# A graph layer: edges ranked in one pass, and 25 groups' last normalisation on GpSimd

**Profile.** One profiled execution on the slowest core, in us unless ns is written; L12 is line 12 of the kernel. 1 busy time (PEld: TensorE's weight loads), 2 busy tenths in 40 slices (PEclk: granted clock), 3 DMA queues, 4 the chain that ended last, 5 costly groups with the idle time before them and its releaser, 6 DMA issues.

```text
span 1808.0 us, 26484 instructions
## 1 busy us (share of the span) xinstructions
PE 1664.2 (92%) x7089; PEld 914.1 (51%) x7089; DVE 1734.6 (96%) x6037; ACT 1501.0 (83%) x3187; POOL 806.8 (45%) x818
## 2 busy tenths in 40 slices
PE   5889999999989879999999999999999999999994
PEld 3444455455454435545555554555556655545542
DVE  7999999999999969999999999999999999999984
ACT  3668777787787858889899999999999988988892
POOL 0024776212212177637747774777733101333324
PEclk8989999999999979999999999999999999999997
DMA  5011211111121365435444543444432211111100
GB/s 129 24 41 51 60 55 48 57 55 60 56 58 37 58 233 150 126 101 151 134 114 119 149 134 91 121 118 119 113 100 77 70 44 44 44 37 44 43 18 23
DMA packets 158027, 149.43 MB, mean 83 GB/s; under 512 B 60849, under 2 KB 115196, under 8 KB 157750
## 3 DMA queue, kind: packets, MB, share of 16 engines
q1 hardware_dynamic: 130550, 104.89, 20.0%
q0 software_dynamic: 25744, 42.19, 9.0%
q10 hardware_dynamic: 1584, 0.66, 0.1%
HBM read 92.06 MB, written 56.05 MB: 82 GB/s over the span
## 4 chain that ended last, share of the span: by engine, by line
DVE 66%; PE 20%; issue 5%; ACT 4%; DMA 3%; SPq 1%; POOL 0%; DVEq 0%; POOLq 0%
DVE EL L1262 10%; PE bank L966 9%; DVE EL L1259 8%; DVE EL L1252 7%; DVE X L1142 5%; DVE X L1132 4%; DVE stats L1132 4%; DVE S L1142 4%; DVE bank L1259 3%; DVE mv L1137 3%; DVE S L1230 3%; PE bank L953 2%; PE bank L954 2%; ACT EL L786 2%; DVE masks L1312 2%
## 5 line engine op out<-in xcount | busy, mean ns | idle before, releaser
L966 PE MATMUL bank<-EL,wT 128*128 128x512 f32 x1476 | 795.9, 633 | 48.0 <-DVE EL L1262 30.6
L786 ACT ACTIVATE EL<-EL 128x512 f32<-128x512 f32 x984 | 606.9, 635 | 43.8 <-DVE EL L1252 37.6
L779 ACT ACTIVATE EL<-bank 128x512 f32<-128x512 f32 x492 | 291.7, 598 | 126.2 <-PE bank L966 107.4
L777 ACT ACTIVATE EL<-bank,cols 128x512 f32<-128x512 f32 x492 | 333.6, 689 | 59.0 <-PE bank L966 43.2
L966 PEld LDWEIGHTS bank<-EL,wT 128*128 128x128 f32 x1476 | 235.3, 191 | 241.9 <-issue 114.6
L707 POOL DMA_INDIRECT G<-totals,meta x300 | 303.0, 1010 | 97.3 <-issue 90.5
L1262 DVE SCALAR_TENSOR_TENSOR EL<-EL,bank 128x512 f32<-128x512 f32 x492 | 325.8, 672 | 3.8 <-ACT EL L786 3.4
L1259 DVE SCALAR_TENSOR_TENSOR EL<-bank,cols,EL 128x512 f32<-128x512 f32 x369 | 270.3, 736 | 5.7 <-ACT EL L786 5.0
L680 POOL DMA_INDIRECT sorted_rows<-masks,G x100 | 99.0, 990 | 273.4 <-DVE G L1319 248.9
L721 POOL DMA_INDIRECT out<-masks,out_idx x100 | 103.0, 1030 | 263.5 <-DVE masks L1142 239.6
L1252 DVE TENSOR_SCALAR EL<-EL 128x512 f32<-128x512 f32 x492 | 203.7, 427 | 5.5 <-ACT EL L777 5.1
(11 more groups left out here) (177 smaller groups left out, 2522.8 us busy)
## 6 DMA issues: line engine op xcount, KB each, us to landing
X<-in_x SPq DMA_DIRECT2D x98, 256.0 KB
out<-S SPq DMA_DIRECT2D x98, 256.0 KB, 2.4
totals<-G SPq DMA_DIRECT2D x75, 256.0 KB
G<-sorted_src SPq DMA_DIRECT2D x1, 6400.0 KB, 19.8
row_buf<-sorted_src SPq DMA_DIRECT2D x25, 256.0 KB, 3.4
X<-totals SPq DMA_DIRECT2D x25, 256.0 KB
row_buf<-in_src SPq DMA_DIRECT2D x24, 256.0 KB, 3.3
G<-totals,meta POOLq DMA_INDIRECT x300
```

Of the source, the lines that this page charges most:

```text
L777: act.activation(EL[c], bank[:, site_bank(arg, k), :], ACT.Exp, bias=cols[:, SITE_COL[k]:SITE_COL[k] + 1]).then_inc(act_done[c], 1)
L779: act.activation(EL[c], bank[:, site_bank(arg, k), :], ACT.Exp).then_inc(act_done[c], 1)
L786: act.activation(EL[c], EL[c], ACT.Ln, bias=1.0).then_inc(act_done[c], 1)
L966: pe.matmul(bank[:, to, :], wT[:, w_at, :], EL[c], start=False, stop=True, skip_group_check=True).then_inc(pe_done[c], 1)
```

**Old kernel.**

| | before |
|---|---|
| median of 3 runs | 1808.35 us (1804.65 to 1810.73) |
| profiled execution | 1809.79 us, span 1808.0 us |
| TensorE (PE) busy | 1664.2 us, 92% |
| VectorE (DVE) busy | 1734.6 us, 96% |
| ScalarE (ACT) busy | 1501.0 us, 83% |
| GpSimd (POOL) busy | 806.8 us, 45% |
| chain of waits, by engine | DVE 66%, PE 20%, issue 5%, ACT 4%, DMA 3% |
| mean DMA rate | 83 GB/s |

**Task.**

```python
def spmm(x):                                   # in _L0_gnn_ref, three times
    msgs = edge_val[:, None] * x[edge_col]
    return jax.ops.segment_sum(msgs, edge_row, num_segments=n)
...
    x = sp(atomic_embedding)                   # _L1_gnn_ref, sp = softplus
    g = f_ij @ Wg.T
    u = sp(x @ Wi.T + bi)
    msg = sp(x[idx_j] @ Wj.T + bj) * g
    u = u + jax.ops.segment_sum(msg, idx_i, num_segments=x.shape[0])
    for k in range(res_W1.shape[0]):
        h = sp(sp(u) @ res_W1[k].T + res_b1[k])
        u = u + h @ res_W2[k].T + res_b2[k]
    u = sp(u)
    return gate * x + u @ Wv.T + bv
...
edge_index = jnp.stack([src, dst])
x = _layernorm(x + _L0_gnn_ref(x, edge_weight, src, dst, 3), axis=-1)
x = _layernorm(x + _L1_gnn_ref(x, edge_attr_64, edge_index, ...), axis=-1)
```

**Modification.** The counting pass is gone. The ranking pass starts from zero counts, and its final counts give the scan; the first position of each edge's value is then fetched by 100 gathers of one word per edge from a new table, and added to the rank. The ranking is due from 10 us on at 1.6 us a tile, where it was due from 102 us on at 3.0. The last normalisation of groups 0 to 24 is done by GpSimd; all others stay on VectorE.

```diff
     ptr_table = dram("ptr_table", (2 * P * DIG, 1), I32)
+    base_table = dram("base_table", (2 * P * DIG, 1), I32)
...
-        hist, incl, base, ptr_f = (carve(2 * DIG) for _ in range(4))
+        hist, incl, ptr_f = (carve(2 * DIG) for _ in range(3))
...
-        dst_idx, pos_idx = carve(ET, I32), carve(ET, I32)
+        src_idx, dst_idx, first_pos, pos_idx = (carve(ET, I32) for _ in range(4))
...
         def norm_at(i):
 
-            return "dve"
+            return "pool" if i < 25 else "dve"
...
-                step(norm, "norm", "tiles", ("act", "rstd 2", i))
+                step(norm, "norm", "tiles pool" if norm == "pool" else "tiles", ("act", "rstd 2", i))
...
-        PAYLOAD_DUE, PAYLOAD_LAG, WIDE_DUE, WIDE_LAG = 13, 2.0, 30, 9.0
-        HOT_LAG, RANK_DUE, RANK_LAG, MSG_DUE, MSG_LAG = 2.8, 102, 3.0, 805, 9.2
+        PAYLOAD_DUE, PAYLOAD_LAG, WIDE_DUE, WIDE_LAG = 13, 4.0, 10, 8.0
+        RANK_DUE, RANK_LAG, MSG_DUE, MSG_LAG = 10, 1.6, 805, 9.2
 
...
-                    after += [("dve", "pos", g), ("pool", "move", ("ptr", g * TPG + TPG - 1))]
+                    after += [("dve", "pos idx", g), ("pool", "move", ("ptr", g * TPG + TPG - 1))]
...
         def rank_tasks():
             for g in range(EG):
-                task("dve", "count hot", g, "hot four", g * HOT_LAG, ("dve", "count hot", g - 1) if g else ("dve", "columns out", None), ("pe", "count", g - 2) if g > 1 else None)
-                task("pe", "count", g, "count", g * HOT_LAG, ("dve", "count hot", g), ("pe", "count", g - 1) if g else None)
-            task("dve", "scan", None, "scan", EARLY, ("pe", "count", EG - 1))
-            task("pe", "offsets", None, "offsets", EARLY, ("dve", "scan", None), takes=("offsets", None))
-            task("dve", "table", None, "table", EARLY, ("pe", "offsets", None), frees=("offsets", None))
-            task("sp", "table", None, "table out", EARLY, ("dve", "table", None))
-            task("pe", "base", None, "lin", EARLY, ("dve", "table", None))
-            move_tasks("ptr", None, ("sp", "table", None), ("dve", "payload", None))
-            for g in range(EG):
-                task("dve", "row hot", g, "hot rows", RANK_DUE + g * TPG * RANK_LAG, ("sp", "rows wide", g), ("pe", "place", (g - 1) * TPG - 1) if g > 1 else None, ("dve", "row hot", g - 1) if g else ("dve", "table", None))
+                task("dve", "row hot", g, "hot rows", RANK_DUE + g * TPG * RANK_LAG, ("sp", "rows wide", g), ("pe", "place", (g - 1) * TPG - 1) if g > 1 else None, ("dve", "row hot", g - 1) if g else None)
                 for j in range(TPG):
                     t = g * TPG + j
                     task("dve", "tile hot", t, "hot one", RANK_DUE + t * RANK_LAG, ("pe", "cum", t - 2 * TPG) if t >= 2 * TPG else None,
-                         ("dve", "rank", t - 2 * TPG) if t >= 2 * TPG else None, ("dve", "tile hot", t - 1) if t else ("dve", "table", None))
-                    task("act", "cum copy", t, "copy", RANK_DUE + t * RANK_LAG, ("pe", "cum", t - 1) if t else ("pe", "base", None), ("pe", "place", t - 2) if t > 1 else None)
-                    task("pe", "cum", t, "cum", RANK_DUE + t * RANK_LAG, ("act", "cum copy", t), ("dve", "tile hot", t), frees=("counts", None) if t == ET - 1 else None)
+                         ("dve", "rank", t - 2 * TPG) if t >= 2 * TPG else None, ("dve", "tile hot", t - 1) if t else ("dve", "columns out", None))
+                    task("act", "cum copy", t, "copy", RANK_DUE + t * RANK_LAG, ("pe", "cum", t - 1) if t else None, ("pe", "place", t - 2) if t > 1 else None)
+                    task("pe", "cum", t, "cum", RANK_DUE + t * RANK_LAG, ("act", "cum copy", t), ("dve", "tile hot", t))
                     task("pe", "place", t, "place", RANK_DUE + t * RANK_LAG, ("dve", "row hot", g), ("pe", "cum", t), ("pe", "place", t - 1) if t else None, takes=("place", t))
                     task("dve", "rank", t, "rank", RANK_DUE + t * RANK_LAG, ("pe", "place", t), ("dve", "tile hot", t), ("dve", "pos", g - 1) if g else None,
                          ("dve", "rank", t - 1) if t else None, frees=("place", t))
                 task("dve", "pos", g, "pos", RANK_DUE + (g * TPG + TPG) * RANK_LAG, ("dve", "rank", g * TPG + TPG - 1))
+            task("dve", "scan", None, "scan", EARLY, ("pe", "cum", ET - 1), frees=("counts", None))
+            task("pe", "offsets", None, "offsets", EARLY, ("dve", "scan", None), takes=("offsets", None))
+            task("dve", "table", None, "table", EARLY, ("pe", "offsets", None), frees=("offsets", None))
+            task("sp", "table", None, "table out", EARLY, ("dve", "table", None))
+            move_tasks("base", None, ("sp", "table", None))
+            for g in range(EG):
+                task("dve", "pos idx", g, "var", EARLY, ("pool", "move", ("base", g * TPG + TPG - 1)), ("dve", "pos", g), ("dve", "pos idx", g - 1) if g else None)
+            move_tasks("ptr", "base", ("dve", "payload", None))
...
+            if one[1] == two[1] == "move" and (one[2][0], two[2][0]) == ("ptr", "sort"):
+                return False
...
-        TURN = {"ptr": 0, "targets": 1, 0: 2, 1: 3, 2: 4, "sources": 5}
+        TURN = {"base": 0, "ptr": 1, "targets": 2, 0: 3, 1: 4, 2: 5, "sources": 6}
...
-                    sp.dma_start(ptr_table.rearrange("(c p l) o -> p c (l o)", c=2, l=DIG), ptr_i.rearrange("p (c l) -> p c l", c=2)).then_inc(ptr_stored, 16)
+                    for to, words in ((base_table, base_i), (ptr_table, ptr_i)):
+                        sp.dma_start(to.rearrange("(c p l) o -> p c (l o)", c=2, l=DIG), words.rearrange("p (c l) -> p c l", c=2)).then_inc(ptr_stored, 16)
...
-                if what == "ptr":
+                if what == "base":
                     if t == 0:
-                        pool.wait_ge(ptr_stored, 16)
+                        pool.wait_ge(ptr_stored, 32)
                         pool.wait_ge(idx_ready, 1)
+                    pool.indirect_dma_start(first_pos[:, t:t + 1], None, base_table,
+                                            bass.IndirectOffsetOnAxis(ap=src_idx[:, t:t + 1], axis=0)).then_inc(done, 16)
+                elif what == "ptr":
+                    if t == 0:
                         pool.wait_ge(attr_loaded, 16 * (EG + 1))
                     pool.indirect_dma_start(payload_i[:, t, 2:3], None, ptr_table,
                                             bass.IndirectOffsetOnAxis(ap=dst_idx[:, t:t + 1], axis=0)).then_inc(done, 16)
...
+                if op == "norm":
+                    of, use, c = of_group(arg)
+                    Yc = y_of(use, c, of)
+                    pool.wait_ge(act_tail[c], after(ACT_TAIL, use, "rstd 2"))
+                    for j in range(TPG):
+                        last = pool.tensor_scalar(Yc[:, tile(j)], Yc[:, tile(j)], mv[c][:, 1, j, 0:1], rs[c][:, 1, j:j + 1], ALU.subtract, ALU.mult)
+                    last.then_inc(normed[c], 1)
+                elif op[0] == "move out":
...
-                    pe.wait_ge(cum_copied, ET)
+                    pe.wait_ge(scan_ready, 1)
...
-            pe.matmul(bank[:, b, :], zeros_w[:], zeros_r[:], start=True, stop=False, skip_group_check=True)
+            pe.matmul(bank[:, b, :], zeros_w[:], zeros_r[:], start=True, stop=False, skip_group_check=True).then_inc(cum_added, 1)
...
-                elif op == "count":
-                    b = bank_of["counts", None]
-                    for j in range(TPG):
-                        pe.wait_ge(onehot_ready, arg * TPG + j + 1)
-                        for c in range(2):
-                            mm = pe.matmul(bank[:, b, c * DIG:(c + 1) * DIG], oh_hi[arg % 2][j][:, c * P:(c + 1) * P], oh_lo[arg % 2][j],
-                                           start=False, stop=True, skip_group_check=True)
-                        mm.then_inc(hist_added, 1)
...
-                elif op == "base":
-                    pe.wait_ge(ptr_ready, 1)
-                    pe.matmul(bank[:, bank_of["counts", None], :], ident[:], base, start=True, stop=False, skip_group_check=True).then_inc(cum_added, 1)
...
+                    dve.tensor_copy(src_idx, e_cols[:, 0, :])
...
-                elif op == "count hot":
-                    if arg > 1:
-                        dve.wait_ge(hist_added, (arg - 1) * TPG)
-                    for j in range(TPG):
-                        tile_onehots_of(arg * TPG + j).then_inc(onehot_ready, 1)
                 elif op == "scan":
-                    dve.wait_ge(hist_added, ET)
...
-                        dve.scalar_tensor_tensor(out=base[:, w], in0=incl[:, w], scalar=offs[:, c:c + 1], in1=hist[:, w], op0=ALU.add, op1=ALU.subtract)
+                        dve.scalar_tensor_tensor(out=base_i[:, w], in0=incl[:, w], scalar=offs[:, c:c + 1], in1=hist[:, w], op0=ALU.add, op1=ALU.subtract)
...
-                    if arg < 2 * TPG:
-                        dve.wait_ge(hist_added, ET)
-                    else:
+                    if arg >= 2 * TPG:
...
```

(30 more changed lines are left out.)

**Forecast.** VectorE was taken as the bound, busy 1734.6 of 1808 us. Less 91.8 us it has 1643; roughly 70 idle makes 1713, plus 10 for TensorE and 20 for contention 1743 us, 8 in 10 between 1715 and 1785.

**Effect.** The edit saved 3.0% of the run time.

| | before | after |
|---|---|---|
| median | 1806.5 us (1804.26 to 1810.73, 4 runs) | 1752.51 us (1749.12 to 1758.23, 4 runs) |
| ratio | 1 | 0.9702, 95% interval 0.9668 to 0.9736 |
| span of the profiled execution | 1808.0 us | 1752.5 us |
| VectorE busy / idle | 1734.6 / 73.4 us | 1676.4 / 76.1 us |
| TensorE busy | 1664.2 us | 1626.5 us |

The kernel became 3.0% faster, 54 us. Idle is the span less the busy time. Of the 55.5 us between the two spans, VectorE's busy time accounts for 58.2 and its idle time for -2.7.

The account below looks back on a forecast made before the run.

Parts of the forecast that it names:

- VectorE would lose 91.8 us: On VectorE: one pass of one-hots instead of two saves 56.6 us, 100 last normalisations moved off save 35.2 us.
- VectorE's idle time would stay near 70 us: VectorE's roughly 70 us idle, mostly start, sorted-source broadcast stall and tail, stays: 1643 us of work becomes 1713 us.
- GpSimd's normalising would stretch VectorE's instructions by 20 us: GpSimd's 100 normalisations, planned at 0.9 us each, use SBUF beside VectorE and stretch its instructions by 20 of 90 us.
- TensorE would come close to its limit and cost 10 us: Early stage, TensorE 91% busy: with VectorE relieved, TensorE comes close to its own limit, adding 10 us.
- 54.6 us of matmuls were to go: TensorE loses 200 count matmuls of 273 ns, 54.6 us, leaving it 1610 us.
- The sum, 1743 us: Whole kernel: 1713 us plus 10 us for TensorE's limit and 20 us of stretched VectorE instructions; 3.6% faster.
- the two surcharges of 30 us in all: Added to 1713 us: 10 us for TensorE near its limit, 20 us for VectorE instructions stretched by GpSimd's normalisations.
- The 100 more gathers "need not hold back anything later": On GpSimd, busy 807 of 1808 us: gathers of about 1 us each delay nothing, with ranking in the first 200 us.
- The way to slower, starved chains of groups and full contention (1825 us): Dense early ranking and queued GpSimd normalisations starve six group chains, contention takes 90 us: about 1825 us; slower given 0.06.

**Why the prediction was right, and where its sizes were off.**

The prediction was 1743 us, within 1715 to 1785, and 1752.5 was measured (before: 1806.5). The main cause is the one it gave: VectorE sets the time, and instructions left it. VectorE's busy time fell by 58.2 us and its idle time rose by 2.7, and the span fell by 55.5. The test was to give VectorE the 200 one-hot instructions back with everything else unchanged: the kernel took 1790.8 us, 37 us more. With the 25 groups' normalisation put back on VectorE it took 1772.5 us, 19 us more. Together that is 56 us, the gain of 54 within the uncertainty.

- **VectorE would lose 91.8 us.** This step was mis-sized: it lost 58.2. The sum took counts times the mean duration of one instruction (286 and 280 ns for the one-hots, 352 for a normalisation). But neighbouring instructions overlap by some 0.08 us: a one-hot of 0.28 us is followed by the next after 0.195 us, so 200 of them are 39 us and not 56.6 (39.7 us of busy time came with them when they were put back). A normalisation of 352 ns is 258 ns from its start to the next instruction's, so 100 of them are 26 us and not 35.2. That makes 65 us. About 6 us came back as the instructions that stayed took longer, counted the same way; 3.7 of them are the clamps (a minimum with a constant, 128x512). With the one pass alone, and no normalisation on GpSimd, the clamps had grown by 2.8 us already, so that part is not GpSimd's, and its cause stays open. The Trainium skill, Vector Engine (DVE) Microarchitecture Reference, § 5.2, puts the fixed cost of a VectorE instruction on streams of 4-byte integers at about 75 ns after queue overlap; the trace agrees that neighbours overlap, with 0.195 us from start to start for 0.28 us of duration, and no run here measures the fixed cost by itself.
- **VectorE's idle time would stay near 70 us.** Right: 73.4 before, 76.1 after.
- **GpSimd's normalising would stretch VectorE's instructions by 20 us.** The mechanism is there, at less than half the size. Counted from start to start, 26 us of normalisations left VectorE. With them moved in the kernel before and nothing else, the engine's busy time fell by 18.1 us, so 8 us came back; beside the one pass it fell by 21.7 us, so 4 came back. The first of these kernels took 1785.8 us against 1808.3. In it a one-hot took 226 ns from start to start while GpSimd normalised and 196 ns while it did not. The Trainium skill, GPSIMD Engine Reference, § 1 Specifications, says that GpSimd shares its SBUF interfaces with VectorE and names the kinds of VectorE instruction that contend; the trace agrees that some kinds lengthen and others do not, as the statistics instructions took 195 ns either way.
- **TensorE would come close to its limit and cost 10 us.** It came close, busy 96 of 100 us from 100 to 200 and 95 from 200 to 300, but no such loss is seen: VectorE's idle time rose by 2.7 us in all. Its relief was mis-sized like VectorE's: 54.6 us of matmuls were to go, and its busy time fell by 37.7. TensorE does count a little: with the 200 count matmuls put back alone the kernel took 1763.7 us, 10 us more.
- **The sum, 1743 us.** It came within 10 us by luck. About 27 us too much was taken away (91.8 for 65), and the two surcharges of 30 us in all stand for about 9 (6 us of longer instructions, 2.7 of idle time); the two errors nearly cancelled.
- **The 100 more gathers "need not hold back anything later", as the ranking is pulled forward to the first 200 us or so.** The condition is right and the ease was wrong. The ranking took until 301 us, and the sorted rows are loaded at 749 us and not at 623. With the 100 gathers made twice the kernel took 1836.2 us, 82 us more; with the one pass, but the ranking due from 102 us at 3.0 us a tile as before, it took 1892.7 us, slower than the kernel before by 4.6%. So the early ranking is a condition of the gain: a one-pass ranking can start its gathers only when the last tile is counted (301 us here, 538 at the old pace). The normalisations on GpSimd delay the same gathers: with them back on VectorE the sorted rows were loaded at 716 us, 33 us earlier. Moving them was still worth 19 us, but it uses up slack of which the edge work has little.
- **The way to slower, starved chains of groups and full contention (1825 us),** was not seen: VectorE is busy 99.1 and 99.7 of 100 us from 100 to 200 and from 200 to 300. The way that exists was another one, the edge work arriving late.

What stays open: the one pass alone gained 35 us, while the one-hots and the matmuls that it removes were worth 37 and 10 when put back one at a time. VectorE's side adds up: with the one pass alone its busy time fell by 36.5 us and its idle time went from 73.4 to 73.8. So it is the matmuls' 10 us that are not found again. They were put back into the ranking, where TensorE is busy 95 to 96 of 100 us, and had stood before it, where TensorE was busy 76 of the first 100 us; that may be the reason, and so may the later edge work, but no run isolates either, and 12 us are at the edge of what these runs resolve.

**What to carry to other kernels.**

When an engine is full, price an instruction on it by the time from its start to the next one's start, and not by its mean duration times its count. The busy time of its line's group is no safe stand-in: for one-hots of two lines in turn it gave 56.4 us where 39 were true. When work is moved into a chain that runs beside the full engine, look at when that chain delivers and not at how busy its engine is: GpSimd was busy 57% of the span, and by the estimate from the doubled gathers (128 us later, 82 us slower) the chain still had room for only a third of 100 more. The share of the chain of waits was no guide to it either: GpSimd has 23% of it in the changed kernel, 0% with only the normalisations back on VectorE, and 3% in the kernel where its doubled gathers cost 82 us. Dropping a pass that gave an early result (the table after the first pass) makes everything behind it wait for the remaining pass, so that pass has to come first.

**What the runs showed of the hardware.**

- VectorE's instructions overlap in the trace: one-hots of 128x256 in bf16 last 0.28 us and start 0.195 us apart, and the engine's busy time rose by 39.7 us for 200 of them. A normalisation of 128x128 in f32 lasts 352 ns and the next instruction starts 258 ns after it.
- A gather of 128 rows keeps GpSimd busy for about 0.98 us, and the next follows about 0.3 us later: 100 gathers of one word each had 98.1 us busy and 28.3 us of gaps.
- GpSimd takes 875 ns for the normalisation of a 128x128 tile in f32 (901 ns in the kernel with the two-pass ranking) where VectorE takes 352, and 87 to 89 us of that beside a VectorE at 99% cost VectorE 4 to 8 us. Sharing was cheaper than expected.
- Idle stretches took TensorE's clock with them: in the kernel with the late ranking TensorE was busy 46 of 100 us from 1300 to 1400, and its granted clock was 0.62 on average, between the levels of 1.2 and 2.4 GHz; in the stretch before, at 96 of 100 us, it was 1.00.
